# Last mixture layer of a four-layer kernel: batches of 6, 6 and 4 sequences, two PSUM banks for the down projection, counts issued earlier, and the zeroing of its row buffers moved into the state-space layer

### Which function is being tuned?

```python
x = L0_attn_x                                                    # (16, 512, 128)
x = _layernorm(x + _L0_attn_ref(x, L0_attn_W), axis=-1)          # linear attention
x = _layernorm(x + _L0_ffn_ref(x, ...), axis=-1)                 # 32 experts, top 4, capacity 128
x = _layernorm(x + _L1_attn_ref(x, ...), axis=-1)                # selective state-space layer
x = _layernorm(x + _L1_ffn_ref(x, ...), axis=-1)                 # 8 experts, top 2, and a shared one
...
def _L1_ffn_ref(x, gate_w, gate_b, w1, b1, w3, b3, w2, b2, sw1, sb1, sw3, sb3, sw2, sb2):
    scores = jax.nn.softmax(xf @ gate_w.T, axis=-1)
    _, idx = lax.top_k(scores + gate_b, K)                       # K = 2, E = 8, H = 176
    ...
    h = jax.nn.silu((x @ w1 + b1) * (x @ w3 + b3))               # per expert; the same for the shared one
    return h @ w2 + b2
```

### Which lines change?

The batches become 6, 6 and 4 sequences (16, 16 and 12 units, still 44), the late shared units belong to sequences 2 to 5, and the combines move to other places in the order. The down projection writes two PSUM banks in turn, so that unit g waits for the reading of unit g-2 instead of g-1. The counting matmuls of batch 0 stand ahead of the transposes of the second unit. The zeros come from a tile of their own, filled by GpSimd, and are written after the first state-space loads (buffer 0) and after those of the next turn (buffers 1 and 2), instead of ahead of the weight packing.

```diff
-N_CONST = N_EARLY + 11
+N_CONST = N_EARLY + 12
...
-BATCH = (5, 6, 5)
+BATCH = (6, 6, 4)
...
-LATE = (1, 2, 3, 4)
-S_ORDER = (0,) + tuple(range(5, NB)) + LATE
+LATE = (2, 3, 4, 5)
+S_ORDER = (0,) + tuple(range(6, NB)) + (1,) + LATE
...
-COMBINE_AT = [36, 38, 40, 42, 44, 46, 48, 50, 52, 55, 57, 59, 61, LAST, LAST, LAST]
+COMBINE_AT = [35, 37, 39, 41, 43, 45, 49, 51, 53, 56, 58, 60, 61, LAST, LAST, LAST]
...
+        blank = sb("blank", [P, D])
...
-        xu_ps, h1_ps, h3_ps, hb_ps, yu_ps = bank[2], bank[3], bank[4], bank[7], bank01[:, 0, :]
+        xu_ps, h1_ps, h3_ps, hb_ps, yu_ps = bank[2], bank[3], bank[4], bank[7], [bank01[:, k, :] for k in range(2)]
...
             def clear_rows(k):
                 n = units_of[k] * SEQ // P
                 sp.dma_start(xs_d[k][:, :].rearrange("(p a) d -> p a d", p=P),
-                             zero[:, 0:D].rearrange("p (a d) -> p a d", a=1).to_broadcast([P, n, D])).then_inc(packed, 16)
-
-            for b in range(len(BATCH)):
-                clear_rows(b)
+                             blank[:, :].rearrange("p (a d) -> p a d", a=1).to_broadcast([P, n, D])).then_inc(packed, 16)
+
...
                 if f:
                     spread_rows(f)
+                if not s and not m:
+                    sp.wait_ge(const_rdy, N_CONST)
+                    clear_rows(0)
+                elif not m:
+                    for b in range(1, len(BATCH)):
+                        clear_rows(b)
...
+            make(gp.memset(blank[:, :], 0.0))
...
-                act.activation(yu[e % 3][:, :, :], blk4(yu_ps), ACT.Copy).then_inc(yu_rdy, 1)
+                act.activation(yu[e % 3][:, :, :], blk4(yu_ps[g % 2]), ACT.Copy).then_inc(yu_rdy, 1)
...
-                need(pe, yu_rdy, g)
+                need(pe, yu_rdy, g if g in (N_FIRST, N_FIRST + N_UNIT) else g - 1)
...
-                    mm(yu_ps[:, tile(k)], hg[g % 2][:, tile(k)], w[:, W2A:W2B], start=True, stop=False)
-                    last = mm(yu_ps[:, tile(k)], hgb[g % 2][:, tile(k)], w[:, W2B:BIAS], start=False, stop=True)
+                    mm(yu_ps[g % 2][:, tile(k)], hg[g % 2][:, tile(k)], w[:, W2A:W2B], start=True, stop=False)
+                    last = mm(yu_ps[g % 2][:, tile(k)], hgb[g % 2][:, tile(k)], w[:, W2B:BIAS], start=False, stop=True)
...
                 for g in range(lo - 1, hi + 3):
+                    if g == 0:
+                        count(0)
                     if g + 1 < hi and g + 1 != N_FIRST:
                         rows_up(g + 1)
-                    if g == 0:
-                        count(0)
```

More of the change, by code:

```diff
@@ L1822, in add_shared @@
                     dve.wait_ge(of_rdy, 2 * TT * (q + 1))
-                    tt(acc[:, of_seq(q), :], blk4(yu_ps), acc[:, of_seq(q), :], ALU.add).then_inc(yu_rdy, 1)
+                    tt(acc[:, of_seq(q), :], blk4(yu_ps[g % 2]), acc[:, of_seq(q), :], ALU.add).then_inc(yu_rdy, 1)
                     dve.wait_ge(yu_rdy, g + 1)
@@ L1826, in add_shared @@
                 else:
-                    tt(acc[:, of_seq(q), :], blk4(yu_ps), x3_of(q), ALU.add).then_inc(yu_rdy, 1)
+                    tt(acc[:, of_seq(q), :], blk4(yu_ps[g % 2]), x3_of(q), ALU.add).then_inc(yu_rdy, 1)
             def statistics(q):
```

### What does the profiler show before the change?

The page is one execution under the profiler, slowest core; times in us unless marked ns, Lnnn a source line. Parts: engine busy times, 40 slices in busy tenths (PEclk is TensorE's granted clock), DMA queues, the critical chain, the costliest instruction groups (busy, mean ns, idle before and its releaser), DMA issues.

```text
span 1776.4 us, 23168 instructions
## 1 busy us (share of the span) xinstructions
PE 1416.1 (80%) x5886; PEld 842.3 (47%) x5886; DVE 1351.9 (76%) x2623; ACT 972.3 (55%) x1680; POOL 1367.4 (77%) x948
## 2 busy tenths in 40 slices
PE   5778744426899889988988898899888788999980
PEld 3666543312344334433433343344334567999860
DVE  3888821113999999999999999999999566557775
ACT  2665511104665666566556655665564455888763
POOL 2656565744999999999999999999998467775755
PEclk7999955557999899899998998999999898999995
DMA  5433377433322332243223322432430523555524
GB/s 147 124 108 109 101 227 141 62 42 126 127 65 87 129 137 61 78 136 127 64 83 137 111 69 94 137 101 61 144 126 7 154 67 93 158 156 143 151 78 133
DMA packets 195131, 195.44 MB, mean 110 GB/s; under 512 B 22520, under 2 KB 174008, under 8 KB 190776
## 3 DMA queue, kind: packets, MB, share of 16 engines
q1 hardware_dynamic: 172280, 168.95, 29.3%
q0 software_dynamic: 22784, 25.71, 7.2%
HBM read 137.26 MB, written 59.80 MB: 111 GB/s over the span
## 4 chain that ended last, share of the span: by engine, by line
PE 45%; DVE 26%; issue 15%; POOL 6%; DMA 3%; ACT 2%; DVEq 1%; SPq 1%; POOLq 0%; ACTq 0%
PE bank L1334 15%; DVE hst L1751 12%; PE bank L1289 6%; DVE prod L1773 3%; PE bank L1450 2%; PE bank L1440 2%; PE bank L1427 2%; PE bank L1451 2%; POOL yg L886 2%; PE bank L1424 2%; PE bank L1323 2%; PE bank L1347 2%; PE bank L1287 1%; PE bank L1301 1%; POOL xe L753 1%
## 5 line engine op out<-in xcount | busy, mean ns | idle before, releaser
L819 POOL TENSOR_TENSOR dbx<-u,ball 128x1024 f32<-128x1024 f32 x256 | 613.1, 2490 | 6.0 <-POOL u L856 3.6
L1751 DVE TENSOR_TENSOR_SCAN hst<-bank,dbx 128x512 f32<-128x512 f32 x512 | 592.0, 1205 | 10.1 <-ACT bank L1023 5.2
L1334 PE MATMUL bank<-prod,ident 128*128 128x512 f32 x1024 | 522.9, 649 | 22.2 <-DVE prod L1773 18.3
L1023 ACT ACTIVATE bank<-dt,aneg 128x511 f32<-128x511 f32 x512 | 346.2, 687 | 277.5 <-DVE hst L1751 275.8
L1334 PEld LDWEIGHTS bank<-prod,ident 128*128 128x128 f32 x1024 | 210.6, 208 | 268.7 <-issue 216.2
L1773 DVE TENSOR_TENSOR prod<-hst,bank 128x1024 f32<-128x1024 f32 x192 | 233.4, 1216 | 17.2 <-DVE hst L1751 13.8
L828 POOL TENSOR_TENSOR prod<-hst,call 128x1024 f32<-128x1024 f32 x64 | 160.4, 2506 | 30.2 <-DVE hst L1751 30.1
L886 POOL DMA_INDIRECT yg<-expert_rows,row_of x128 | 125.1, 977 | 63.0 <-issue 37.8
L1318 PE MATMUL bank<-parts,sel_c 128*128 128x512 bf16 x192 | 76.5, 400 | 70.9 <-DVE prod L1773 70.3
L1289 PE MATMUL bank<-x2T,inc 128*128 128x512 f32 x256 | 116.1, 596 | 0.0
L874 POOL DMA_INDIRECT sorted_rows<-x3b,row_of x88 | 86.8, 987 | 37.9 <-issue 25.6
(11 more groups left out here) (293 smaller groups left out, 2776.3 us busy)
## 6 DMA issues: line engine op xcount, KB each, us to landing
ball<-b_rows SPq DMA_DIRECT2D x32, 2048.0 KB, 7.1
call<-b_rows SPq DMA_DIRECT2D x16, 1024.0 KB, 9.5
xr<-sorted_rows SPq DMA_DIRECT2D x44, 256.0 KB, 3.2
expert_rows<-yu SPq DMA_DIRECT2D x44, 256.0 KB, 2.5
sorted_rows<-zero SPq DMA_DIRECT2D x2, 3584.0 KB
xg_rows<-xg SPq DMA_DIRECT2D x16, 320.0 KB, 2.5
xt<-in_x SPq DMA_DIRECT2D x16, 256.0 KB, 3.0
xT<-in_xT SPq DMA_DIRECT2D x16, 256.0 KB, 3.1
```

The lines of the kernel that those rows point to most:

```text
L819: gp.tensor_tensor(dbx[n % NDB][:, :, :], u[s.par][:, :, :], ball[:, n:n + 1, :].to_broadcast([P, NH, SEQ]), ALU.mult).then_inc(dbx_rdy, 1)
L1023: act.activation(da_ps[h][:, 1:SEQ], dt_[s.par][:, h, 1:SEQ], ACT.Exp, scale=aneg[:, h, n:n + 1]).then_inc(da_rdy, 1)
L1334: last = mm(y_ps[:, h, :], ident[:, :], from_[:, h, :], start=False, stop=(n == NS - 1), skip_group_check=True)
L1751: dve.tensor_tensor_scan(h_of[:, h, :], da_ps[h][:, :], dbx[n % NDB][:, h, :], 0.0, ALU.mult, ALU.add).then_inc(scan_rdy, 1)
```

### How fast was the old version?

| what | value |
|---|---|
| measured | 1770.59 us (1769.54 to 1775.92) |
| profiled execution | 1778.03 us, span 1776.4 us |
| busy over the span | TensorE 80%, GpSimd 77%, VectorE 76%, ScalarE 55% |
| expert stage | first gather 254.50 us, last add 379.8 us |
| SyncE's issue of the zeros (11.3 MB, 3 DMAs) | 232.54 us, over 27.11 us |
| DMA share, 240 to 260 and 260 to 280 us | 0.98, 0.98 |
| DMA share, 320 to 340 and 340 to 360 us | 0.39, 0.36 |
| state-space layer, 440 to 460 us | GpSimd busy 20.00 of 20, DMA share 0.05 |
| first send of the last layer | 1397.91 us |
| TensorE busy per 20 us, 1440 to 1460, 1460 to 1480, 1480 to 1500, 1500 to 1520 us | 15.33, 16.83, 16.38, 17.18 |
| TensorE busy per 20 us, 1520 to 1600 us | 20.00 in each |
| last send, first fetch | 1574.67 us, 1575.94 us |
| fetches of the second batch begin; of the third batch | 1640.98 us; 1713.59 us |

### What was expected?

It took GpSimd's gathers to bound the end and a chain of gathers, small matmuls and indirect adds the expert stage. Terms -10 + 1 - 10 + 1 - 3 - 1 - 1 = -23 us gave 1747 us, between 1737 and 1758.

### What happened to the run time?

Run time went down by 1.5%.

The changed kernel takes 1745.92 us (median, 1742.75 to 1749.1) against 1771.31 us of the kernel before in the same comparison (1769.54 to 1775.92): a ratio of 0.9849, 95% interval 0.983 to 0.9869, or 25.4 us between the medians.

What follows compares the result with a forecast made beforehand.

Steps and rivals of the forecast that it cites:

- The tail: End of the kernel, GpSimd's indirect gathers: 32 instead of 40 after the last routed store, one every 1.25 us: -10 us.
- The extra 1 us for a stall: Second batch's 48 gathers (60 us) facing 12 units (about 61 us) instead of 14, so just fitting: +1 us.
- The expert stage: Chain of gathers, small matmuls and indirect adds, with DMA engines filled by 11.3 MB of zeros; zeros gone: -10 us.
- two late adds: Expert stage: two indirect adds took 7.97 and 4.79 us where a later one took 3.04: 6.7 us too much.
- as much again: Expert stage: queueing ahead of neighbouring gathers and adds should be worth as much as the 6.7 us; -10 us taken altogether.
- The price of the zeros in the state-space layer: Moved zeros land where DMA share is low, but the full GpSimd waits for loads queued behind them: +1 us.
- The strongest counter-case: Moved zeros delay GpSimd's residual loads about 25 us, weight packing loads the expert stage: about 1786 us; slower given 0.02.
- the 9 us of the forecast: Zeros' net gain: 10 us in the expert stage with 1 us given back in the state-space layer.
- The second bank: Last layer: down projection waits 9.7 us for VectorE to empty one bank; second bank returns perhaps a third: -3 us.
- the routed units stay 44: Last layer: with 44 routed units still, the unit stream reaches its last store at about the same time.
- The counts ahead of the late-loaded second unit: Last layer: the sends start about 5 us sooner, but the stream only about 1 us: -1 us.
- One combine fewer among the routed units: Last layer's routed units: one combine fewer among them, -1 us.

Runs made afterwards that it cites:

- first trace before: The kernel before, unchanged, in its first profiled execution: 1778.03 us, 7 us above its median.
- second trace before: The kernel before, unchanged, profiled once more: that execution took 1770.86 us; measured 1773.09 us, ratio 1.0013 to the kernel before.

### Why was the prediction right in its total and wrong in several of its terms?

The main cause of the 25 us is in the last layer, twice. First, the gathers behind the last routed unit are 32 instead of 40, which is 9.9 us of the span. Second, the stream of units, counted from the state-space layer's last store, reaches its last store after 304.1 us, where three traces with the old batches, counts and single bank have 315.3, 319.0 and 321.3 us. Two parts of the change make that gain. The second bank for the down projection shortens the stretch up to the add behind the twelfth shared unit: 84.7 to 85.0 us in the three traces with two banks, 90.1 to 95.1 us in the five with one. The new batches shorten the next stretch, to the store of the fifth routed unit: 25.6 to 26.0 us in the four traces that have them, 30.8 to 31.9 us in the four that don't. With one bank put back the changed kernel takes 1756.0 us and not 1745.9 us. The zeros moved out of the expert stage bring the rest: with them put back it takes 1751.7 us.

- The tail was forecast at 10 us for 8 gathers at 1.25 us each. It is right: 52.2 and 52.7 us from the last store to the last gather became 42.8 us. With the batches changed alone the kernel took 1762.9 us against 1770.9 us. The extra 1 us for a stall did not come: the second batch's 48 gathers fitted beside the 12 units.
- The expert stage was forecast at 10 us, of which 6.7 us was read from two late adds and the rest assumed for neighbouring gathers and adds. The 6.7 us were there: first gather to last add fell from 125.8 to 119.5 us, 6.3 us. The "as much again" that was added without a row was not: no trace shortened the stage by more than 7 us. This doubling is a step that failed.
- The price of the zeros in the state-space layer was forecast at 1 us, for loads that GpSimd waits for behind them. It was 3.0 us against the kernel with the zeros put back, and not by that way. A load behind the zeros did take 24.00 us to issue, but was needed only later; what cost was GpSimd standing idle for 2.99 us between two products of the first turn, on nothing that the profile shows. The strongest counter-case, residual loads that hold GpSimd back by 25 us, did not happen. The zeros' net is therefore some 3 to 4 us by the traces, 2.2 us alone (not told apart from none) and 5.8 us within the whole change by the medians, and not the 9 us of the forecast.
- The second bank was forecast at 3 us, "perhaps a third" of the 9.7 us in which the down projection waits for VectorE, since VectorE's routing work stays. It was 10.1 us within the change. The step that failed is the size of this term. VectorE's work does stay, but with one bank it stood in series with TensorE: place the batch, add the finished unit out of the bank, only then let the next down projection start, 4.37 us late. With two banks TensorE does a whole down projection in the meantime. The Trainium skill, page "PSUM — Partial Sum Buffer", section "Summary: rules for kernel authors", says to read one bank while the matmul writes a different one. By that rule these waits should go with the second bank, and the changed kernel's trace agrees: 6.5 us of waiting for the add with one bank put back, none among the leading waits with two. With the banks alone added to the kernel before, 3.3 of its 9.7 us were left. The clock moves too: over the 30 us from 65 us after the state-space layer's last store, on the heels of these waits, the mean granted clock was 0.77 with one bank put back and 0.95 with two. In other traces with one bank it was 0.86 to 0.90, so part of the 10.1 us may be a clock that another execution would not show. Added alone to the kernel before, the bank was worth 4.5 us in the medians, with an interval that still holds no difference.
- The batches were given nothing in the stream: "the routed units stay 44", so that it would reach its last store at about the same time. This step failed too. The third batch has 16 tiles to place instead of 20, and its experts are chosen one unit earlier; the stretch in which it is placed fell by about 5 us, as said above.
- The medians of the parts alone are 8.0 us (batches), 4.5 us (banks) and 2.2 us (zeros), 14.7 us together, while the change brings 25.4 us. That could look as if bank and batches helped each other, but the stretches of the stream do not show it. From the last state-space store until the third batch is placed it takes 107.2 to 112.1 us in the three traces with neither, 101.4 us with the batches alone, 101.7 us with the banks alone and 93.8 us with the whole change: the two gains add, as far as the 5 us between the first three let one see. The gap between the medians stays unexplained. One candidate is the state-space layer, whose length depends on how many of its turns are short: five in all three traces that have both the new batches and the earlier counts, none to four in the other five, and each is worth some 1.4 us.
- The counts ahead of the late-loaded second unit were forecast at 1 us in the stream and 5 us in the sends. The first send comes 1.8 us after the last state-space store instead of 6.3 to 6.8 us, so the 4.5 us are there. The first add comes after 10.7 to 11.0 us instead of 12.9 to 14.6 us, but at the eleventh add nothing is left of it: 74.4 us in the changed kernel, 74.5 us with the banks alone. The counts' move was not run alone.
- One combine fewer among the routed units was forecast at 1 us. Between the fifth and the last routed store there are 194.3 to 194.4 us in all five traces with one bank, whatever the batches: nothing. With two banks it is 193.5 us.

The forecast asked 3 to 6 us too much of the zeros, 7 us too little of the bank and 5 us too little of the batches. That the total of 1747 us came within 1.1 us of the measurement is therefore luck; only the tail and the two late adds were right for their reason.

What stays open: what GpSimd waited for in its 2.99 us, and where the medians of the parts lose 10 us against the whole. Writing the zeros some us later in the state-space layer would tell the first, and was not tried.

### What carries over to other kernels?

When a consumer engine does other in-order work between producing and emptying a PSUM bank, read the chain through that work: a wait of "matmul on add" whose add is 0.7 us long prices the work in front of the add, and a second bank can return most of it. Where a phase ends in a serial run of indirect DMAs after the last compute, make the last batch the smallest that its predecessor's run still fits beside, and ask what the smaller batch saves on the way there. Don't double a wait read from rows for neighbours that no row shows. And where executions of one kernel differ by several us, compare parts by the stretch that they touch, in several traces: here one trace of the old stream as the yardstick gave a gain of 11.2 us, another 17.2 us.

### What did the runs show of the hardware?

The state-space layer has two rhythms. A turn takes 58.3 us, or alternately 59.4 and 60.1 us, in the same program; by the spacing of the stores the short turns come within the first five or six, none in the first trace before, one with the batches alone, three in the second trace before and with the banks alone, four with the zeros alone and five in the other three, and once the long turns have set in they stay until the layer runs out. The granted clock goes with it. Two windows of 60 us of the changed kernel, one in short turns and one in long ones:

```profile
620.00:680.00 60.00, 53.19 (x139) 23.88 (x140) 57.78 (x67) 37.18 (x58) 57.36 (x33) 0.97 0.30 102
...
860.00:920.00 60.00, 54.27 (x134) 24.16 (x136) 55.99 (x66) 36.37 (x58) 55.56 (x32) 0.91 0.29 102
```

The clock is 0.97 in the one and 0.91 in the other (other windows of long turns have 0.91 or 0.94), and GpSimd and VectorE, at 57.4 and 57.8 us of 60, are nearly full only in the first. Each long turn costs some 1.4 us, so the number of short turns alone moves a profile of this kernel by 7 us between none and five. Which comes first, the clock or the longer turn, was not tried.
